# LayerNorm statistics from accumulated row sums and ScalarE squares, the residual added by VectorE, and moved TensorE work in a one-core decoder layer

### Which function is being tuned?

```python
def _layernorm(x, axis=-1, eps=1e-05):
    m = jnp.mean(x, axis=axis, keepdims=True)
    v = jnp.var(x, axis=axis, keepdims=True)
    return (x - m) / jnp.sqrt(v + eps)
...
    x = x + _L0_attn_ref(_layernorm(x, axis=-1), L0_attn_weight_qkv, L0_attn_weight_proj)
    x = x + _L0_xattn_ref(_layernorm(x, axis=-1), ctx_1024, L0_xattn_Wq, L0_xattn_bq, L0_xattn_Wk, L0_xattn_bk)
    x = x + _L0_ffn_ref(_layernorm(x, axis=-1), L0_ffn_w_gate, L0_ffn_w_up, L0_ffn_w_down, L0_ffn_up_reorder_index, L0_ffn_down_reorder_index)
...
    def _L0_ffn_ref(x, w_gate, w_up, w_down, up_reorder_index, down_reorder_index):
...
        qx, sx, sc = _reorder_quantize_x(xf, up_reorder_index)
        g = _qlinear(qx, sx, sc, w_gate, up_reorder_index, out_idx=down_reorder_index)
        u = _qlinear(qx, sx, sc, w_up, up_reorder_index, out_idx=down_reorder_index)
        t = jax.nn.silu(g) * u
        qt, st, sct = _reorder_quantize_x(t, down_reorder_index)
        y = _qlinear(qt, st, sct, w_down, down_reorder_index)
```

### What does the change do?

The LN2 and LN3 statistics no longer use VectorE's batch-norm instructions. The adds that write x1 and x2 are now both VectorE instructions that also give the sum of each row, and ScalarE squares the scaled deviations of each tile with an accumulated sum. The first add takes the place of both the identity matmul and ScalarE's copy. GpSimd turns the sums into reciprocal deviations and computes `z_scale`. ScalarE scales one more tile of the first half instead of GpSimd. Several pieces of the order move on each engine: the transposes of the down weights stand behind the mix of half 0, the transposes of half 1's x1 behind the second gate, and the sum of the gate weights ahead of the probabilities. What the diff leaves out is the same edit in declarations, and the renaming of the tile statistics of LN1.

```diff
@@ -42,6 +42,10 @@
+    VAR_UNIT = float(HID) ** -3
     first_pair = [q * (q + 1) // 2 for q in range(SEQ)]
...
@@ -87,12 +91,16 @@
             "p (h c t) -> p h c t", h=HALVES, c=KC)
-        stats = sb("stats", [P, 3, NT, 6])
-        mv = sb("mv", [P, 3, NT, 2])
+        stats = sb("stats", [P, NT, 6])
+        mv = sb("mv", [P, NT, 2])
+        row_sum = sb("row_sum", [P, 2, NT])
+        row_var = sb("row_var", [P, 2, NT])
+        squares = sb("squares", [P, NT, HID], BF16)
         veps = sb("veps", [P, 3, NT])
...
+        z_negstep = sb("z_negstep", [P, NT])
         shift = sb("shift", [P, NT])
...
@@ -151,7 +159,7 @@
         QX_BANKS = [(0, 1), (4, 5)]
-        DOWN_T_BANKS, WEIGHT_BANKS = (4, 5), [(2, 3), (4, 5)]
+        DOWN_T_BANKS, WEIGHT_BANKS = (4, 5), [(2, 3), (6, 7)]
         QKV_BANKS = [(0, 1, 2, 3), (2, 3, 4, 5)]
...
@@ -286,11 +294,26 @@
-            def inverse_deviation(ln, h, added, ready):
+            def inverse_deviation_2(h):
                 sl = slice(h * SEQ, (h + 1) * SEQ)
-                gp.wait_ge(added, h + 1)
-                gp.tensor_tensor(rstd[:, ln, sl], veps[:, ln, sl], neg_half[:, :], ALU.pow).then_inc(ready, 1)
+                gp.wait_ge(var_ready[0], (h + 1) * SEQ)
+                gp.tensor_scalar(veps[:, 1, sl], row_var[:, 0, sl], VAR_UNIT, EPS, ALU.mult, ALU.add).then_inc(veps_step, 1)
+                gp.wait_ge(veps_step, 2 * h + 1)
+                gp.tensor_tensor(rstd[:, 1, sl], veps[:, 1, sl], neg_half[:, :], ALU.pow).then_inc(rstd2_ready, 1)
+            def inverse_deviation_3(h):
+                sl = slice(h * SEQ, (h + 1) * SEQ)
+                gp.wait_ge(var_ready[1], (h + 1) * SEQ)
+                gp.tensor_scalar(veps[:, 2, sl], row_var[:, 1, sl], VAR_UNIT * HID ** 2, EPS * HID ** 2,
+                                 ALU.mult, ALU.add).then_inc(veps_step, 1)
+                gp.wait_ge(z_inv_ready, h + 1)
+                gp.tensor_scalar(z_negstep[:, sl], z_step[:, sl], -1.0, 1.0, ALU.mult, ALU.mult).then_inc(rstd3_ready, 1)
+                gp.wait_ge(veps_step, 2 * h + 2)
+                gp.tensor_tensor(rstd[:, 2, sl], veps[:, 2, sl], neg_half[:, :], ALU.pow).then_inc(rstd3_ready, 1)
+                gp.wait_ge(rstd3_ready, 2 * h + 2)
+                gp.tensor_tensor(z_scale[:, sl], z_negstep[:, sl], rstd[:, 2, sl], ALU.mult).then_inc(z_scale_ready, 1)
...
@@ -333,17 +356,16 @@
                 gp.wait_ge(dev_ready, (h + 1) * SEQ)
-                gp.wait_ge(proj_ps, 2 * h + 2)
-                for n in range(max(h * SEQ, 1), (h + 1) * SEQ):
+                gp.wait_ge(x1_out, 2 * h + 2)
+                for n in range(h * SEQ + (2 if h == 0 else 0), (h + 1) * SEQ):
                     gp.tensor_scalar(z_val[:, n, :], dev_sb[:, n, :], z_inv[:, n:n + 1], 1.0,
...
             over_scale(1)
-            inverse_deviation(1, 0, veps2_ready, rstd2_ready)
-            inverse_deviation(2, 0, veps3_ready, rstd3_ready)
+            inverse_deviation_2(0)
             z_over_scale(0)
-            inverse_deviation(1, 1, veps2_ready, rstd2_ready)
+            inverse_deviation_3(0)
...
@@ -363,11 +385,13 @@
                 if n == 1:
-                    inverse_deviation(2, 1, veps3_ready, rstd3_ready)
-                if n == 2:
-                    z_over_scale(1)
+                    inverse_deviation_2(1)
                 if n + 1 < NT:
                     scale_silu(n + 1)
+                if n == 1:
+                    z_over_scale(1)
+                if n == 2:
+                    inverse_deviation_3(1)
                 if 3 <= n:
...
@@ -421,12 +445,11 @@
                     n = h * SEQ + 2 * u + j
-                    pe.matmul(x1_ps(n), ident[:, :], x_sb[:, n, :], start=True, stop=False)
                     if j == 0:
...
                         last = pe.matmul(x1_ps(n), attT[:, h, c, (2 * u + j) * P:(2 * u + j + 1) * P],
-                                         wprojT[:, c, :], start=False, stop=(c == KC - 1))
+                                         wprojT[:, c, :], start=(c == 0), stop=(c == KC - 1))
                 last.then_inc(proj_ps, 1)
...
@@ -632,7 +655,6 @@
             cross_T(1)
-            down_weights_T()
             cross_T(2)
...
@@ -640,16 +662,16 @@
             mix(0, 1)
+            down_weights_T()
             pe.wait_ge(w_row_out, 1)
...
             project(1, 0)
+            pe.wait_ge(attT_out, 4)
+            weights_T(0)
             project(1, 1)
-            weights_T(0)
-            for u in range(2):
-                residual_T(1, (6, 7), u)
-            pe.wait_ge(x1_out, 4)
+            pe.wait_ge(x1_out, 2)
             weights_T(1)
...
@@ -657,9 +679,12 @@
             gate(1)
+            pe.wait_ge(qwT_out, 6)
+            for u in range(2):
+                residual_T(1, (6, 7), u)
+            gate(2)
+            up(1)
             mix(1, 0)
-            up(1)
-            gate(2)
             mix(1, 1)
...
@@ -711,16 +736,27 @@
-                act.wait_ge(mean3_ready, h + 1)
                 for n in range(h * SEQ, (h + 1) * SEQ):
-                    act.activation(dev_sb[:, n, :], x2_sb[:, n, :], ACT.Identity, bias=mv[:, 2, n, 0:1],
-                                   scale=-1.0).then_inc(dev_ready, 1)
-            def x1_out_of_psum(h, u):
-                act.wait_ge(proj_ps, 2 * h + u + 1)
-                n = h * SEQ + 2 * u
-                copy(x1_sb[:, n:n + 2, :].rearrange("p n i -> p (n i)"), bank[X1_BANKS[h][u]][:, :]
-                     ).then_inc(x1_out, 1)
+                    if n % 2 == 0:
+                        act.wait_ge(x2_ready, n // 2 + 1)
+                    act.activation(dev_sb[:, n, :], x2_sb[:, n, :], ACT.Identity, bias=row_sum[:, 1, n:n + 1],
+                                   scale=-float(HID)).then_inc(dev_ready, 1)
+            def squares_of_x1(h):
+                for n in range(h * SEQ, (h + 1) * SEQ):
+                    if n % 2 == 0:
+                        act.wait_ge(x1_out, n // 2 + 1)
+                    act.activation(squares[:, n, :], x1_sb[:, n, :], ACT.Square, bias=row_sum[:, 0, n:n + 1],
+                                   scale=-float(HID), accum_out=row_var[:, 0, n:n + 1]).then_inc(var_ready[0], 1)
+            def squares_of_deviations(h):
+                act.wait_ge(dev_ready, (h + 1) * SEQ)
+                act.wait_ge(var_ready[0], (h + 1) * SEQ)
+                for n in range(h * SEQ, (h + 1) * SEQ):
+                    act.activation(squares[:, n, :], dev_sb[:, n, :], ACT.Square,
+                                   accum_out=row_var[:, 1, n:n + 1]).then_inc(var_ready[1], 1)
...
@@ -777,9 +813,10 @@
                 act.wait_ge(z_inv_ready, h + 1)
+                act.wait_ge(x1_out, 2 * h + 2)
                 for n in range(h * SEQ, (h + 1) * SEQ):
                     magnitude(z_big[:, n, :], dev_sb[:, n, :], z_inv_big[:, n:n + 1]).then_inc(z_big_ready, 1)
-                    if n == 0:
+                    if n < 2:
                         copy(z_val[:, n, :], dev_sb[:, n, :], scale=z_inv[:, n:n + 1]).then_inc(z_val0_ready, 1)
...
@@ -869,32 +906,34 @@
                 keys_values(1, s)
-            over_scale(0)
-            x1_out_of_psum(0, 0)
-            over_scale(1)
-            x1_out_of_psum(0, 1)
+            over_scale(0, 0, FT)
+            over_scale(1, 0, 4)
+            cross_out(0)
+            cross_out(1)
+            over_scale(1, 4, FT)
+            cross_out(2)
             exp_scores(1)
+            cross_out(3)
+            half_T(x1T, 0, (0, 1), x1T_ps, x1T_out)
+            squares_of_x1(0)
             act.wait_ge(w_row_ps, 1)
             copy(w_row[0:2 * FT + KC, :], bank[3][0:2 * FT + KC, 0:P]).then_inc(w_row_out, 1)
-            for q in range(SEQ):
-                cross_out(q)
-            half_T(x1T, 0, (0, 1), x1T_ps, x1T_out)
             act.activation(warm[:, :], ones[:, 0:1], ACT.Silu)
             down_weights_out(1)
+            deviations(0)
+            squares_of_deviations(0)
             attention_out(1, 0, 2)
-            deviations(0)
             attention_out(1, 1, 3)
-            x1_out_of_psum(1, 0)
             z_over_scale(0)
-            x1_out_of_psum(1, 1)
             gate_up_weights(0)
             z_T(0, 0, QX_BANKS[0][0])
-            half_T(x1T, 1, (6, 7), x1T_ps, x1T_out)
             z_T(0, 1, QX_BANKS[0][1])
             silu(1)
+            half_T(x1T, 1, (6, 7), x1T_ps, x1T_out)
+            squares_of_x1(1)
             for n in range(NT + 1):
...
@@ -909,6 +948,8 @@
                     t_over_scale(n)
+                if n == 2:
+                    squares_of_deviations(1)
                 if n >= 1:
...
@@ -926,34 +967,24 @@
-            def tile_statistics(ln, tiles):
-                for n in tiles:
-                    h, s = n // SEQ, n % SEQ
-                    if s % 2 == 0:
-                        if ln == 0:
-                            dve.wait_ge(x_in[2 if h else s // 2], 16)
-                        elif ln == 1:
```

(79 more changed lines are left out.)

### What does the profiler show before the change?

One profiled execution on the slowest core, in us unless ns is written; L12 is line 12 of the kernel. 1 busy time (PEld: TensorE's weight loads), 2 busy tenths in 40 slices (PEclk: granted clock), 3 DMA queues, 4 the chain that ended last, 5 costly groups with the idle time before them and its releaser, 6 DMA issues.

```text
span 124.7 us, 1748 instructions
## 1 busy us (share of the span) xinstructions
PE 94.0 (75%) x525; PEld 68.5 (55%) x525; DVE 109.4 (88%) x222; ACT 78.7 (63%) x167; POOL 64.8 (52%) x95
## 2 busy tenths in 40 slices
PE   3828999999999989999968834055487185866980
PEld 3727657479968958998735522032334143443950
DVE  0569699899799999999798899999989999999972
ACT  4056678657649989275897183983296759547740
POOL 7077898877269960076706801929208538252200
PEclk9995599999999999999999999555558975555599
DMA  3999102232200026000000000000000110111012
GB/s 84 264 380 294 53 0 75 75 89 84 63 3 3 0 66 212 3 0 0 0 0 5 0 0 0 0 0 0 3 0 0 42 42 0 42 47 42 3 42 84
DMA packets 6549, 6.54 MB, mean 52 GB/s; under 512 B 1566, under 2 KB 5676, under 8 KB 6540
## 3 DMA queue, kind: packets, MB, share of 16 engines
q1 hardware_dynamic: 5260, 4.99, 13.1%
q0 software_dynamic: 544, 1.44, 3.9%
q10 hardware_dynamic: 736, 0.00, 0.3%
HBM read 5.38 MB, written 1.06 MB: 52 GB/s over the span
## 4 chain that ended last, share of the span: by engine, by line
PE 25%; DVE 23%; POOL 20%; issue 14%; ACT 13%; DMA 3%; SPq 0%; DVEq 0%; ACTq 0%; POOLq 0%
POOL x_sb L338 5%; POOL wgu_sb L303 5%; PE bank L487 4%; ACT w_big L703 4%; DVE stats L939 4%; PE bank L415 4%; PE bank L402 3%; DMA x_sb<-in_x_dram 3%; POOL area L355 3%; PE bank L536 3%; DVE t_sb L1123 3%; PE bank L439 3%; PE bank L603 3%; DVE x_sb L1099 2%; DVE x_sb L1078 2%
## 5 line engine op out<-in xcount | busy, mean ns | idle before, releaser
L355 POOL TENSOR_TENSOR area<-area,wsb_gu 128x352 f32<-128x352 f32 x16 | 16.0, 1023 | 12.7 <-DVE qt L1155 6.4
L487 PE MATMUL bank<-qguT,qxT 128*128 128x352 bf16 x64 | 15.8, 389 | 3.7 <-DVE x_sb L1078 2.7
L293 POOL TENSOR_TENSOR rstd<-veps,neg_half 128x4 f32<-128x4 f32 x4 | 5.5, 1378 | 19.3 <-DVE veps L955 19.2
L536 PE MATMUL bank<-qwdT,qtT 128*128 128x256 bf16 x48 | 9.6, 357 | 6.0 <-ACT qtT L700 6.0
L703 ACT ACTIVATE t_big<-t_sb,t_inv 128x704 bf16<-128x704 f32 x8 | 7.0, 881 | 10.6 <-DVE t_inv L1140 10.6
L939 DVE BATCH_NORM_STATS2 stats<-x_sb 128x6 f32<-128x256 f32 x24 | 8.6, 415 | 4.7 <-DMA x_sb<-in_x_dram 4.6
L487 PEld LDWEIGHTS bank<-qguT,qxT 128*128 128x128 bf16 x64 | 7.0, 117 | 9.2 <-DVE x_sb L1078 3.1
L525 PE MATMUL bank<-identb,qt 128*128 128x128 bf16 x48 | 5.9, 283 | 7.9 <-DVE qt L1155 7.9
L402 PE MATMUL bank<-wqkvT,z1T 128*128 128x384 f32 (+1 forms) x32 | 11.3, 512 | 0.0
L536 PEld LDWEIGHTS bank<-qwdT,qtT 128*128 128x128 bf16 x48 | 5.1, 122 | 9.8 <-ACT qtT L700 8.4
L525 PEld LDWEIGHTS bank<-identb,qt 128*128 128x128 bf16 x48 | 4.1, 124 | 11.4 <-issue 6.2
(11 more groups left out here) (128 smaller groups left out, 255.6 us busy)
## 6 DMA issues: line engine op xcount, KB each, us to landing
out_dram<-x_sb SPq DMA_DIRECT2D x8, 128.0 KB, 1.7
wd_sb<-in_L_ffn_w_down_dram SPq DMA_DIRECT2D x2, 352.0 KB, 5.7
wsb_gu<-scale_rows SPq DMA_DIRECT2D x2, 352.0 KB, 3.7
x_sb<-in_x_dram SPq DMA_DIRECT2D x2, 256.0 KB, 3.7
x_sb<-in_x_dram SPq DMA_DIRECT2D x1, 512.0 KB, 6.9
ctx_sb<-in_ctx_dram SPq DMA_DIRECT2D x1, 512.0 KB, 8.2
wqkv_sb<-n_L_attn_weight_qkv_dram SPq DMA_DIRECT2D x1, 384.0 KB, 5.1
wproj_sb<-_L_attn_weight_proj_dram SPq DMA_DIRECT2D x1, 256.0 KB, 4.6
```

The costliest lines, as they stand in the source:

```text
L355: gp.tensor_tensor(sg[:, n % 2, cols], sg[:, n % 2, cols], wsb_gu[:, 1, cols], ALU.mult).then_inc(sg_scaled, 1)
L487: last = pe.matmul(bank[FFN_BANKS[k][a]][:, 0:FH], qxT[:, n, c, :], qguT[:, c, a, k * FH:(k + 1) * FH], start=(c == 0), stop=(c == KC - 1))
L536: last = pe.matmul(bank[b][:, 0:HID], qtT[:, n % 2, t, :], qwdT[:, t, :], start=(t == 0), stop=(t == FT - 1))
```

### How fast was the old version?

| What | Value |
|---|---|
| time, median of 3 runs | 126.74 us (126.62 to 127.0) |
| time of the profiled execution | 126.47 us |
| its span in the trace | 124.7 us |
| VectorE (DVE) busy | 109.4 us (88%) |
| TensorE (PE) busy | 94.0 us (75%) |
| ScalarE (ACT) busy | 78.7 us (63%) |
| GpSimd (POOL) busy | 64.8 us (52%) |
| VectorE busy from 35 to 62 us | 25.45 of 27.00 us |
| VectorE busy from 62 to 91 us | 27.49 of 29.00 us |
| VectorE busy from 91 us to the end | 30.04 of 33.70 us |

### What was predicted before the run?

VectorE was taken to bound the kernel from 35 us to the end. Its 4.7 us less work minus about 2.7 us of waits and delays gave 2.0 us gained, so 124.7 us, range 122.9 to 126.6.

### Faster or slower?

Change in run time: -3.2%.

The kernel after takes 122.75 us (122.57 to 122.91, 4 runs), beside 126.87 us (126.62 to 127.07, 4 runs) for the kernel before measured with it. The ratio is 0.9676, 95% interval 0.9651 to 0.9700: 4.1 us faster. The profiled executions took 126.47 and 122.91 us, with spans of 124.7 and 121.1 us.

What follows compares the result with a forecast made beforehand.

Steps and rivals of the forecast that it cites:

- The work term: VectorE sheds statistics blocks of 7.7 us and z_scale products of 0.3 us, takes on adds of 3.3 us: 4.7 us less.
- the term for new waits: Waits and delays added on VectorE around LN2, LN3, the gate and tile 4, about 2.7 us taken off the gain.
- The wait for rstd before the mix add of half 0: LN2 of half 0: VectorE waits about 1 us for four ScalarE squares and then a GpSimd power of 1.0 us.
- The wait for it in half 1: LN2 of half 1: VectorE waits about 0.5 us for rstd before the mix add.
- The wait for the first gate matmuls: LN3's squares delay half 1's attention copy, projection, weight transposes and first gate matmuls: 1 us more of VectorE waiting.
- the price of a square: On ScalarE, 0.4 to 0.5 us plus a 0.22 us accumulator read, about 2.6 us for four.
- The loss near tile 4: Squares of half 1 stand ahead of a down transposition copy and the silu of tile 4, costing some tenths.
- The other side: Accumulated adds cost VectorE a few tenths more each and ScalarE's chain comes last in both halves: 127.5 us; slower, chance 0.11.

### Why the change gained about twice what was forecast

The forecast was 124.7 us, range 122.9 to 126.6: 2.0 us gained, as 4.7 us less work for VectorE minus 2.7 us of new waits. The kernel took 122.75 us, just below the range.

**Main cause.** VectorE is the bound, and the change takes work from it. With the four blocks of LN2 and LN3 statistics put back into the new kernel, with results that nobody reads, it took 129.76 us instead of 122.75: 7.0 us of the 8.2 us that they held VectorE there come back. In the kernel before the blocks held it for 8.0 us (2.2, 1.9, 2.0 and 1.9 us, each from its first statistic to the next instruction), and two small products for 0.1 us more. VectorE takes on 2.8 us of residual adds, by the timeline after: 1.38 us for four of them in half 1 (63.20 to 64.58 us) and as much in half 0. That leaves about 5.2 us, and the time fell by 4.1 us (126.87 to 122.75 us, ratio 0.9676, interval 0.9651 to 0.9700). The rest went into new waits.

**The work term was right.** It was forecast as 4.7 us less for VectorE; its busy time fell by 4.6 us, from 109.4 to 104.8 us. The agreement is partly luck. The four blocks were priced at 7.7 us, from the one of 1.9 us, and held VectorE for 8.0 us; the two products, priced at 0.3 us by their durations, held it for 0.1 us, as they overlap their neighbours. The adds were priced at 3.3 us and cost 2.8 us, since such an add takes 0.34 us from start to start. The row sums, left unpriced, cost almost nothing: their read of 0.08 us overlaps the next add, and four mix adds take 1.63 us with a sum and 1.57 us without. And instructions of VectorE that became shorter or longer, which the forecast didn't have, nearly cancel, as told below.

**The step that failed is the term for new waits.** It was put at 2.7 us, of which VectorE's idle time shows 1.0 us (15.3 to 16.3 us). The profiled executions bear out the sum: 4.6 us less busy minus 1.0 us more idle is the 3.6 us between their spans; the medians differ by 4.1 us. Part by part:

- The wait for rstd before the mix add of half 0, forecast 1 us, is 0.94 us. The size was right by luck. It was reckoned as four squares, at 2.6 us, and then a power of 1.0 us; the four squares took 2.0 us and the power 1.90 us. With the power at 1.01 us, as in half 1, the wait would have been close to nothing, by the timeline.
- The wait for it in half 1, forecast 0.5 us, is not there: the power ended at 71.82 us and the mix add began at 72.33 us. A wait of 0.57 us for the gate matmuls of tile 3 came in its place.
- The wait for the first gate matmuls, forecast 1 us, is not there: VectorE starts that scaling 0.1 us after its last add. The wait ahead of the rounding of half 0 even shrank, from 0.93 to 0.48 us. The mis-sized part is the price of a square, here of the squares of LN3 that stand ahead of a copy on ScalarE. Four squares were put at 2.6 us, by adding the duration of an instruction to that of its accumulator read; the two overlap, and four took 1.61 us. That difference is the whole 1 us. With three squares more, 1.2 us of ScalarE, the forecast wait appears, 0.93 us, and the time rises by 1.6 us, from 122.74 to 124.38 us. So the chain from squares over attention copy and projection to gate was seen rightly, and only its length was wrong.
- The loss near tile 4, forecast as some tenths, is 0.5 us on balance: VectorE is 4.1 us ahead of the kernel before at tile 3, 4.9 us at tile 4 and 3.6 us at tile 5. It comes as longer instructions, not as waits of VectorE. The silu of tile 4 waits 1.56 us for z_scale, so GpSimd's scaling of it comes late, and behind it the scaling of tile 5 and an output add fall beside VectorE's t_scale, 0.90 us there instead of 0.22, and qt, 1.30 us instead of 0.89. With 0.24 us at the sums of t these are 1.3 us; 0.8 us of longer instructions at tile 3 of the kernel before went away. No run separated the squares' part in this.

**What the forecast did not see: 1.3 us from a moved collision, and as much lost to others.** A collision is here an instruction of VectorE that takes longer beside one of GpSimd. The forecast took the order of GpSimd's list for neutral. In the kernel before, the power for LN3 of half 1 stood ahead of the scaling of tile 2's silu and waited 6.38 us for VectorE's statistics. The scaling, stuck behind it, then ran beside VectorE's t_scale (0.90 us instead of 0.22) and qt (1.50 us instead of 0.89). The change put the power further back. Changing only this order in the kernel before took VectorE's stretch from the gate scaling of tile 3 to the maxima of half 1's rows from 4.09 to 2.79 us and the time from 127.0 to 125.6 us (ratio 0.9866, interval 0.9787 to 0.9946). Holding the scaling back in the kernel after brought the stretch back to 4.10 us and took 124.58 us instead of 122.75. So this relief is shown, but it doesn't explain why the gain exceeded the forecast: besides the 0.5 us near tile 4, about 1.0 us goes ahead of the mix add of half 0, where a difference of the scores took 1.36 us instead of 0.60 and a sum of weights 1.94 us instead of 1.75. Both kernels have GpSimd scale weights beside that difference, and why it took longer is not shown. The sign of the relief stood in VectorE's timeline before the change: the instruction on 128x2 elements that took 0.90 us there took 0.22 us at other tiles. The Trainium skill, page "SBUF — State Buffer", section "Who interferes with whom", has VectorE and GpSimd share a pair of SBUF ports. It names as contenders, on VectorE's side, `tensor_scalar` in a two-port mode and, beside a GpSimd instruction that reads SBUF, any instruction with two inputs in SBUF, but not one with a single SBUF input outside those modes. The traces agree in the main: t_scale stretched from 0.22 to 0.90 us and the two-input qt from 0.89 to 1.50 us, while the batch-norm statistics, with one input, kept their 1.40 us for four tiles beside the same work of GpSimd. Beside GpSimd's scaling of weights, at 42.32 us in the kernel before, four of them took 1.52 us.

**The other side.** The forecast named accumulated adds a few tenths dearer and waits in both halves as the way to 127.5 us. Neither came in full: the adds with a sum were hardly dearer, and of the waits for the squares' results only the 0.94 us in half 0 came.

**Parts of the change with no effect of their own.** With the down transposes back in their old place the kernel took 122.81 us, which is the same. TensorE is not the bound there. Its granted clock from 42 to 50 us fell from 1.00 to 0.79, and the mix of half 0 took 5.40 us instead of 3.72, yet its add waited for GpSimd's power. The residual's move to VectorE was not run alone, and neither were ScalarE's extra tile and the other moves of order. By the timelines the residual's move costs VectorE 2.8 us and takes identity matmuls of 0.59 us a tile from TensorE and 2.4 us of copies from ScalarE; without it the row sums of x1 would have to come from elsewhere.

### What carries over to other kernels?

Price an instruction in a run by its start-to-start distance in the timeline, not by the sum of durations in the groups: reads of an accumulator overlap on both ScalarE and VectorE. Before summing removed work, look at the bounding engine for small instructions that last several times their usual length, and ask which instruction of GpSimd stands beside them and what it waited behind; a change of order there was worth 1.3 us in this kernel, beside 5.2 us of removed work. Then follow the moved work on: here other instructions grew longer by about as much. A wait in an in-order list holds up all that stands behind it, even work whose inputs are long ready.

### What was not expected of the hardware?

- A sum per row on VectorE's fused add is nearly free: four mix adds of 128x256 took 1.63 us with it and 1.57 us without, with the accumulator read (0.08 us) under the next instruction. The residual add with a sum, out of PSUM with one SBUF input, repeats every 0.34 us.
- On ScalarE a square with an accumulated sum repeats every 0.40 us without a bias tile and every 0.49 us with one from the row sums and a scale, in both cases with its read of 0.19 us inside.
- The same power of 128x4 elements on GpSimd took 1.01 us beside VectorE's work on PSUM and 1.90 us when it was issued, at 49.29 us, beside VectorE's products of probabilities and values, which read two SBUF operands and ended at 50.28 us. It ended at 51.19 us, 0.9 us after them: as if it had been held until they were done. In the run with the down transposes moved back, the small scaling ahead of the power was longer in the same way, 0.99 us instead of 0.20. With the statistics put back the power was issued at 49.33 us, just ahead of VectorE's two-input work from 49.41 us on, and took 1.04 us. The Trainium skill, page "SBUF — State Buffer", section "Who interferes with whom", has a VectorE instruction with two SBUF inputs contend with a GpSimd instruction that reads SBUF, and issue order decide who blocks. These times agree; no run here took VectorE's work away to show it.
- TensorE's granted clock was 0.79, between its levels of 1.2 and 2.4 GHz on average, from 42 to 50 us, where it had gaps of 0.4, 0.6 and 1.1 us in its work from 41.4 us on; in the kernel before it was 1.00 there, with gaps of 0.2 us. With the down transposes put back there it stayed at 0.79.
